# Group statistics about a pivot, and another order of early steps and last moves

### What is the reference?

```python
# x: (8, 256, 128, 128) fp32; n = h*w = 16384 tokens, 16 heads of 16 channels
def gn(v, G=32, eps=1e-5):          # mean and variance over 8 channels x 16384 tokens
    g = v.reshape(B, G, C // G, H, W)
    return ((g - mean(g)) / sqrt(var(g) + eps)).reshape(v.shape)

qkv = einsum('bchw,oc->bhwo', gn(x), w_qkv) + b_qkv
q, k, v = split(qkv.reshape(b, n, 16, 48), 3, axis=-1)
k = layernorm(k, kln_w, kln_b)      # over the 16 channels of a head, std with ddof=1
v = layernorm(v, vln_w, vln_b)
kv = einsum('bnhd,bnhe->bhde', k, v) / n
out = x + einsum('bnhd,bhde->bnhe', q, kv)    # back in the layout of x
```

### What was edited?

The mean of the first 24 units becomes a pivot, averaged over the group by one matmul. First deviation and mean square about the pivot are averaged for the first 24 units, then for the last 8, each pair of values in one matmul; VectorE combines both shares into minus the variance. Other units stand before VectorE's two early moves (13 and 22 instead of 14 and 26). TensorE now does early steps 0 to 14, instead of 0 to 13 and then 14 between the two matmuls, ahead of the last averaging matmul of half 1, and 11 warm-up matmuls instead of 13 stand ahead of the first one of half 0. In ScalarE's second to last loop step the last step's moves out of PSUM come first.

```diff
@@ -51,7 +51,7 @@
 EARLY = 2 * len(EARLY_UNITS)
 EARLY_APART = 4
 BIAS_AHEAD = 3
-MOVED_BY_VECTOR = {4: 14, 9: 26}
+MOVED_BY_VECTOR = {4: 13, 9: 22}
 BIASED_BY_POOL = {2: 3}
 
 
@@ -68,6 +68,8 @@
 SCALE_ROWS_AT = CHORE_AT[1:5]
 RELOADED = 22
 KEPT = UNITS - RELOADED
+FIRST_UNITS = 24
+FIRST_SHARE = FIRST_UNITS / UNITS
 AHEAD = 1
 
 Y_SCALE = 64.0
@@ -374,6 +380,13 @@
             i = s % SQS
             return sq[:, i * GT * KV:(i + 1) * GT * KV]
 
+        def pivot_sum(a):
+            return small[:, 8 + a:9 + a]
+
+        def share_sums(a, part):
+            i = 12 + 4 * a + 2 * part
+            return small[:, i:i + 2]
+
         def out_parts(k):
 
 
@@ -594,9 +607,9 @@
                                      scale=gl_inv[:, 2 * m + g:2 * m + g + 1]).then_inc(setup_scaled, 1)
 
             def group_std(a):
-                act.wait_ge(group_sum, 2 * a + 2)
-                nc.scalar.activation(x_scale[:, a:a + 1], small[:, 2 + a:3 + a], ACT.Sqrt,
-                                     scale=1.0 / Y_SCALE ** 2, bias=gn_eps[:, 0:1]).then_inc(std_ready, 1)
+                act.wait_ge(var_ready, a + 1)
+                nc.scalar.activation(x_scale[:, a:a + 1], minus_var[:, a:a + 1], ACT.Sqrt,
+                                     scale=-1.0 / Y_SCALE ** 2, bias=gn_eps[:, 0:1]).then_inc(std_ready, 1)
 
             def normalise(q):
                 u, a = JOBS[q]
@@ -704,14 +717,13 @@
                 if w in SCALE_ROWS_AT:
                     scale_rows(*divmod(SCALE_ROWS_AT.index(w), 2))
                 if w == STEPS - 2:
-                    roots_of_two(w // 2 - 1)
+                    for tiles in LAST_TILES:
+                        move_last(tiles)
                 squares(w)
-                if w >= 2 and w % 2 == 0 and w < STEPS - 2:
+                if w >= 2 and w % 2 == 0:
                     roots_of_two(w // 2 - 1)
                 for q in jobs_at(w):
                     high(q)
-            for tiles in LAST_TILES:
-                move_last(tiles)
             for tiles in LAST_TILES:
                 squares(STEPS - 1, tiles)
             roots(STEPS - 2)
@@ -738,17 +750,34 @@
                         dve.wait_ge(x_in[load], 16)
                     dve.bn_stats(stats[:, a, u, :], first_place(u, a)).then_inc(stats_done, 1)
 
-            def channel_stats(a):
-                dve.wait_ge(stats_done, UNITS * (a + 1))
-                dve.bn_aggr(chan[:, a, :], stats[:, a, :, :]).then_inc(chan_ready, 1)
-
-            def group_mean(a):
-                c = slice(a, a + 1)
-                dve.wait_ge(group_sum, 2 * a + 1)
-                own(dve.tensor_copy(gmean[:, c], small[:, c]))
-                own(dve.tensor_tensor(dev[:, c], chan[:, a, 0:1], gmean[:, c], ALU.subtract))
-                dve.scalar_tensor_tensor(dev2[:, c], dev[:, c], dev[:, c], chan[:, a, 1:2], ALU.mult,
-                                         ALU.add).then_inc(dev_ready, 1)
+            def channel_stats(a, part):
+                units = slice(0, FIRST_UNITS) if part == 0 else slice(FIRST_UNITS, UNITS)
+                dve.wait_ge(stats_done, UNITS * a + units.stop)
+                dve.bn_aggr(chan[:, a, part, :], stats[:, a, units, :]).then_inc(chan_ready, 1)
+
+            def take_pivot(a):
+                dve.wait_ge(group_sum, 3 * a + 1)
+                own(dve.tensor_copy(pivot[:, a:a + 1], pivot_sum(a)))
+
+            def about_pivot(a, part):
+                dve.wait_ge(chan_ready, 2 * a + part + 1)
+                own(dve.tensor_tensor(about[:, a, part, 0:1], chan[:, a, part, 0:1], pivot[:, a:a + 1],
+                                      ALU.subtract))
+                dve.scalar_tensor_tensor(about[:, a, part, 1:2], about[:, a, part, 0:1], about[:, a, part, 0:1],
+                                         chan[:, a, part, 1:2], ALU.mult, ALU.add).then_inc(about_ready, 1)
+
+            def keep_first_share(a):
+                dve.wait_ge(group_sum, 3 * a + 2)
+                own(dve.tensor_scalar(first_share[:, a, :], share_sums(a, 0), FIRST_SHARE, None, ALU.mult))
+
+            def group_variance(a):
+                dve.wait_ge(group_sum, 3 * a + 3)
+                own(dve.scalar_tensor_tensor(both_shares[:, a, :], share_sums(a, 1), 1.0 - FIRST_SHARE,
+                                             first_share[:, a, :], ALU.mult, ALU.add))
+                offset = both_shares[:, a, 0:1]
+                dve.scalar_tensor_tensor(minus_var[:, a:a + 1], offset, offset, both_shares[:, a, 1:2],
+                                         ALU.mult, ALU.subtract).then_inc(var_ready, 1)
+                own(dve.tensor_tensor(gmean[:, a:a + 1], pivot[:, a:a + 1], offset, ALU.add))
 
             def group_scale(a):
                 c = slice(a, a + 1)
@@ -891,11 +920,17 @@
             own(dve.reciprocal(alpha, small[:, 256:256 + 32]))
             own(dve.tensor_scalar(eps_h[:, :], alpha, LN_EPS * W_SCALE * Y_SCALE, None, ALU.mult))
             dve.tensor_scalar(alpha, alpha, W_SCALE, None, ALU.mult).then_inc(setup_alpha, 1)
-            unit_stats(0, range(16, UNITS))
-
-
-            channel_stats(0)
-            group_mean(0)
+            unit_stats(0, range(16, FIRST_UNITS))
+            channel_stats(0, 0)
+            unit_stats(0, range(FIRST_UNITS, FIRST_UNITS + 2))
+            take_pivot(0)
+            about_pivot(0, 0)
+            unit_stats(0, range(FIRST_UNITS + 2, FIRST_UNITS + 4))
+            keep_first_share(0)
+            unit_stats(0, range(FIRST_UNITS + 4, UNITS))
+            channel_stats(0, 1)
+            about_pivot(0, 1)
+            group_variance(0)
             group_scale(0)
             dve.wait_ge(scale_ready, 1)
             for t in range(2):
@@ -913,9 +948,17 @@
                 dve.wait_ge(early_projected, e + 1)
                 dve.tensor_tensor(early_sums(e), pair(e), bias[:, None, :].to_broadcast([P, GT, KV]),
                                   ALU.add).then_inc(early_moved, 1)
-            unit_stats(1, range(done, UNITS))
-            channel_stats(1)
-            group_mean(1)
+            unit_stats(1, range(done, FIRST_UNITS))
+            channel_stats(1, 0)
+            unit_stats(1, range(FIRST_UNITS, FIRST_UNITS + 3))
+            take_pivot(1)
+            about_pivot(1, 0)
+            unit_stats(1, range(FIRST_UNITS + 3, FIRST_UNITS + 6))
+            keep_first_share(1)
+            unit_stats(1, range(FIRST_UNITS + 6, UNITS))
+            channel_stats(1, 1)
+            about_pivot(1, 1)
+            group_variance(1)
             group_scale(1)
 
 
@@ -1009,15 +1052,16 @@
             pe.wait_ge(setup_hi, 3)
             pe.wait_ge(setup_lo, 2)
 
-            def mean_over_group(a):
+            def sum_pivot(a):
                 if a == 0:
                     pe.wait_ge(blocks_made, 3)
-                pe.wait_ge(chan_ready, a + 1)
-                pe.matmul(small[:, a:a + 1], avg, chan[:, a, 0:1], start=True, stop=True).then_inc(group_sum, 1)
-
-            def square_over_group(a):
-                pe.wait_ge(dev_ready, a + 1)
-                pe.matmul(small[:, 2 + a:3 + a], avg, dev2[:, a:a + 1], start=True, stop=True).then_inc(group_sum, 1)
+                pe.wait_ge(chan_ready, 2 * a + 1)
+                pe.matmul(pivot_sum(a), avg, chan[:, a, 0, 0:1], start=True, stop=True).then_inc(group_sum, 1)
+
+            def sum_share(a, part):
+                pe.wait_ge(about_ready, 2 * a + part + 1)
+                pe.matmul(share_sums(a, part), avg, about[:, a, part, :], start=True, stop=True)\
+                  .then_inc(group_sum, 1)
 
             def project(o, u, half_step, t, a, first, last):
 
@@ -1151,19 +1195,23 @@
 
 
 
-            for left, count in ((15, 3), (12, 4), (9, 4), (6, 2)):
+            for left, count in ((15, 3), (12, 4), (9, 4)):
                 pe.wait_ge(stats_done, UNITS - left)
                 unread(count)
-            mean_over_group(0)
-            unread(3)
-            square_over_group(0)
+            sum_pivot(0)
+            unread(1)
+            sum_share(0, 0)
+            unread(2)
+            sum_share(0, 1)
             unread(10)
-            for e in range(EARLY - 2):
+            for e in range(EARLY):
                 project_early(e)
-            mean_over_group(1)
-            project_early(EARLY - 2)
-            square_over_group(1)
-            project_early(EARLY - 1)
+                if e == EARLY - 5:
+                    sum_pivot(1)
+                if e == EARLY - 4:
+                    sum_share(1, 0)
+                if e == EARLY - 2:
+                    sum_share(1, 1)
             project_held(0)
 
             for s in range(STEPS):
```

More of the change, by code:

```diff
@@ L153, in build @@
         stats = sb("stats", [P, HALVES, UNITS, 6], fp32)
-        chan = sb("chan", [P, HALVES, 2], fp32)
-        dev = sb("dev", [P, HALVES], fp32)
-        dev2 = sb("dev2", [P, HALVES], fp32)
+        chan = sb("chan", [P, HALVES, 2, 2], fp32)
+        about = sb("about", [P, HALVES, 2, 2], fp32)
```

(7 more changed lines are left out.)

### What does the profiler show before the change?

How to read it: one execution, slowest core, us unless ns; L and a number is a source line. 1 busy time by engine, 2 the same in 40 slices (tenths; PEclk the granted TensorE clock), 3 DMA queues, 4 the chain that set the end, 5 groups by cost and what they waited for, 6 DMA issues and landing times.

```text
span 327.3 us, 8113 instructions; the slowest of 8 cores (324.4 to 327.3 us)
## 1 busy us (share of the span) xinstructions
PE 305.8 (93%) x3416; PEld 157.7 (48%) x3416; DVE 212.4 (65%) x284; ACT 220.7 (67%) x328; POOL 179.5 (55%) x220
## 2 busy tenths in 40 slices
PE   7971799799999999999999999999899999999996
PEld 7820344354554555555555455554464444444443
DVE  0599699959989999999999999989730000000000
ACT  1032098789979789798986988965416656656655
POOL 4217188327999989999897998996500000000000
PEclk9655899999999999999999999999999999999999
DMA  6999999200202222022220220000005555555555
GB/s 150 295 333 319 329 312 340 84 2 0 66 3 66 68 64 65 6 67 66 66 64 5 66 66 3 4 3 2 2 34 197 211 203 193 213 207 193 208 210 193
DMA packets 17149, 40.73 MB, mean 124 GB/s; under 512 B 2256, under 2 KB 3288, under 8 KB 17112
## 3 DMA queue, kind: packets, MB, share of 16 engines
q1 hardware_dynamic: 16352, 39.77, 36.0%
q10 hardware_dynamic: 760, 0.44, 0.6%
HBM read 23.42 MB, written 16.78 MB: 123 GB/s over the span
## 4 chain that ended last, share of the span: by engine, by line
POOL 35%; PE 27%; DVE 16%; DMA 9%; ACT 4%; SPq 4%; issue 4%; DVEq 0%; ACTq 0%
POOL kv L514 14%; POOL xw L495 8%; DMA xw<-in_x 6%; POOL early L495 6%; PE prod L1108 5%; PE prod L1107 5%; PE prod L1112 5%; DVE stats L739 4%; DVE sigma L837 4%; SPq L404 4%; POOL kv L502 3%; POOL sig_kv L506 3%; PE blend L1107 3%; PE blend L1108 3%; PE blend L1112 3%
## 5 line engine op out<-in xcount | busy, mean ns | idle before, releaser
L647 ACT ACTIVATE sq<-kv 128x960 f32<-128x960 f32 (+1 forms) x65 | 64.0, 986 | 21.6 <-DVE kv L831 21.1
L837 DVE TENSOR_REDUCE sigma<-sq 128x64 f32<-128x960 f32 (+1 forms) x65 | 73.0, 1125 | 0.0
L514 POOL TENSOR_TENSOR kv<-kv,sig_kv 128x512 f32<-128x512 f32 x62 | 65.6, 1061 | 8.4 <-DVE sig_kv L844 8.4
L495 POOL TENSOR_TENSOR xw<-ys,xw 128x512 f16<-128x512 f32 (+1 forms) x41 | 47.1, 1150 | 22.5 <-ACT xw L617 14.9
L669 ACT ACTIVATE kv<-prod,shift,out_scale 128x512 f32<-128x512 f32 (+1 forms) x42 | 32.3, 772 | 21.3 <-PE prod L1112 21.3
L1026 PE MATMUL prod<-w_hi,xw 128*128 128x480 f16 x112 | 41.2, 367 | 0.6 <-POOL early L495 0.6
L1028 PE MATMUL prod<-w_hi,xw 128*128 128x480 f16 x112 | 41.0, 366 | 0.0
L1027 PE MATMUL prod<-w_lo,xw 128*128 128x480 f16 x112 | 41.0, 366 | 0.0
L831 DVE TENSOR_TENSOR kv<-prod,bias 128x960 f32<-128x960 f32 x31 | 35.1, 1131 | 0.5 <-PE prod L1028 0.4
L739 DVE BATCH_NORM_STATS2 stats<-xw 128x6 f32<-128x512 f32 x41 | 25.6, 681 | 11.8 <-DMA xw<-in_x 11.8
L611 ACT ACTIVATE ys<-xw,y_shift,y_scale 128x512 f32<-128x512 f32 x38 | 30.3, 801 | 0.0
(11 more groups left out here) (206 smaller groups left out, 573.0 us busy)
## 6 DMA issues: line engine op xcount, KB each, us to landing
out<-kv SPq DMA_DIRECT2D x63, 256.0 KB, 2.0
xw<-in_x SPq DMA_DIRECT2D x20, 512.0 KB, 18.5
early<-in_x SPq DMA_DIRECT2D x11, 512.0 KB, 3.7
kv<-in_x SPq DMA_DIRECT2D x10, 512.0 KB, 19.9
kv<-in_x SPq DMA_DIRECT2D x3, 256.0 KB, 8.9
early<-in_w_qkv SPq DMA_DIRECT2D x1, 384.0 KB, 7.1
early<-in_w_qkv ACTq DMA_DIRECT2D x1, 384.0 KB, 7.7
xw<-in_x SPq DMA_DIRECT2D x1, 256.0 KB, 21.6
```

What stands on the lines that cost most here:

```text
L495: nc.gpsimd.tensor_tensor(y_lo(u, a)[:, tok], ys[:, q % YS, tok], y_hi(u, a)[:, tok], ALU.subtract).then_inc(split_ready, 1)
L514: nc.gpsimd.tensor_tensor(v, v, sig_kv[:, s % SIGS, :, :, None].to_broadcast([P, GT, HEADS, D]), ALU.mult).then_inc(v_scaled, 1)
L647: nc.scalar.activation(squares_at(s).rearrange("p (t h j) -> p t h j", t=GT, j=J)[:, tiles, :, :], kv[:, s % KVS, tiles, :, 0:J], ACT.Squa ...
L837: dve.tensor_reduce(sigma[:, s % SIGS, tiles, :], squares_at(s).rearrange("p (t h j) -> p t h j", t=GT, j=J)[:, tiles, :, :], AX.X, ALU.ad ...
```

### How fast was the old version?

| what | us |
|---|---|
| median of 3 runs (327.18 to 328.31) | 327.79 |
| the profiled execution's own time | 329.02 |
| its span on the slowest core (core 1) | 327.3 |
| spans of the eight cores | 324.4 to 327.3 |
| busy: PE 305.8, DVE 212.4, ACT 220.7, POOL 179.5 | |
| 34 to 41 us: busy DVE 5.16, PE 5.31, ACT 0.73 | of 7.00 |
| 41 to 60 us: busy DVE 17.96, PE 18.72, ACT 16.16, POOL 15.04 | of 19.00 |
| 76 to 157 us: busy DVE 77.17, ACT 71.84, POOL 75.44 | of 81.00 |

### What was expected?

The prediction took VectorE to set the pace before the main loop, with no slack after: 3.2 us late at the first root, 2.7 after the second half, so 327.8 + 2.7 = 330.5 us, range 328.2 to 332.0.

### What happened to the run time?

The kernel now needs 8.9% more time.

| | median, us | executions | over the kernel before, 95% interval |
|---|---|---|---|
| before, same session | 327.99 (327.18 to 328.85) | 5 | 1 |
| changed | 357.31 (356.58 to 357.61) | 5 | 1.0889 (1.0864 to 1.0915) |

A session is a set of executions made together on one chip. Predicted were 330.5 us, 328.2 to 332.0. The changed kernel is far slower than that. The profiled execution took 356.98 us, its span on the slowest core (core 7) is 355.2 us, and the eight spans are 352.3 to 355.2 us, on both dies alike.

What follows compares the result with a forecast made beforehand.

Steps and rivals of the forecast that it cites:

- VectorE waits for the pivot: Before the loop, first half: pivot comes at about 36.0 us, VectorE there near 33; first root near 42.5, 3.2 us late.
- The tail of the first half: From the aggregate's start to ScalarE's root, first half: estimated 1.8 us instead of 2.63, 0.8 saved.
- The tail of the second half: From the aggregate's start to ScalarE's root, second half: estimated 1.8 us instead of 3.3, 1.5 saved.
- VectorE gets back 0.6 us of idle time in the second half: Second half's statistics, before the loop: VectorE recovers 0.6 us of idle time against its added work.
- the stretch between the roots: Second half: VectorE adds 1.65 us, gets back 0.6 of idle and 1.5 of chain; lateness goes from 3.2 to 2.7 us.
- added work: VectorE, per half, ahead of the last units: an aggregate of 24 units and five small operations, about 1.65 us.
- A delay at the loop's start reaches the end: From the statistics to the loop and through it, the chain of waits has no slack, so the 2.7 us reach the end.
- Putting ScalarE's last moves out of PSUM first gains nothing: At the end: VectorE stands before its last inversion until 232.19 us for GpSimd's product, sums of squares behind; no gain.

### Why was the prediction wrong?

The measured 357.3 us are two losses, 29.3 us in all where 2.7 were predicted. The larger, 22 us, is a stretch of 161 us at a granted clock of 0.81, from 52 us to 213 us, on all eight cores. Here the prediction failed first: it took the clock as it was before and had no term for it. The 22 us are not shown to belong to the change by itself. The same kernel, unaltered, took 335.5 and 335.4 us in two later sessions on two chips, ten executions without the 0.81. But in the session of the 357 us the kernel before took 328.0 us in five executions without it, which points to a part of the change in it there. What set it off stays open: the clock's fall and second rise alone, put into the kernel before by 4.3 us of added VectorE work, brought 334.2 us and no 0.81, and the changed kernel itself had fall and second rise on most cores in both later sessions, without it.

What 0.81 costs can be read: the loop took 181.0 us instead of 160.9, because TensorE, which had slack there, became the bound. The chain of waits went from 27% on TensorE to 89%. The Trainium skill, page "TensorE: Matmul & The Clock Gate", part 1, "Seeing it yourself", tells of a peak-current limiter that takes a die to 13/16 of the clock once three of its cores run dense matmuls, and holds it while the load lasts. The level agrees: 13/16 is 0.8125, and the windows show 0.81. The rest differs here: the ten later executions ran the same matmuls on all eight cores and never showed it, and in the trace that did, the level ended after 160.7 to 161.1 us on every core in the middle of the loop, with the same matmuls going on at 1.00.

The smaller loss is the change's own: 7.6 us in the second session of the changed kernel (335.5 against 327.9 us, clock 1.00 in the loop) and 7.1 in its third (335.4 against 328.3). The prediction had 2.7 us, so it would have been too low by 4.4 to 4.9 us even so. Point by point:

- **VectorE waits for the pivot (the group mean of the first 24 units), since TensorE's warm-up matmuls stand before the matmul that gives it: right.** Predicted were a pivot at 36.0 us, read by VectorE near 33 otherwise, and a first root 3.2 us late. Measured: a wait of 3.1 to 4.1 us, and a root 3.7 us later in the mean over the cores. With the pivot's matmul ahead of the warm-up the kernel took 331.3 us, against 334.45 us with the wait left in and TensorE kept busy.
- **What TensorE does meanwhile was not looked at.** It stood idle for 3.8 us and its clock fell to 0.5. With sixteen more warm-up matmuls in that stretch the kernel took 334.45 us, 6.0 above the kernel before in its session, against 7.1 and 7.6 with the stretch idle: that gave back 1.1 to 1.5 us.
- **The tail of the first half, from the last aggregate of the statistics to ScalarE's root, saves 0.8 us: nearly right, and most of it given back.** It is 1.74 us on the slowest core (1.95 on most), 1.8 estimated, 2.63 before. But VectorE's inverse of that root began 0.80 us after the root's start, where it was 0.30 (39.31 to 39.61 us). This was so in every kernel with the new order; what it comes from stays open.
- **The tail of the second half saves 1.5 us: too large by 0.8.** In the second session it took 2.53 us instead of the 1.8 estimated (3.25 before), as one small operation of VectorE took 1.00 us instead of 0.22, beside an operation of GpSimd (below). In the session at 0.81 the GpSimd operation came a little later and hit VectorE's next one instead (1.14 us instead of 0.15): the root came after 2.12 us, but its inverse 1.05 us after the root.
- **VectorE gets back 0.6 us of idle time in the second half: wrong, and of the change's own loss the step that failed most.** That idle time, a wait for loads, was nearly the slowest core's alone (0.9 us there, 0.3 on one other, none on six): from first to second root that core needed 28.1 us before the change and the other seven 26.6 to 27.1. And VectorE got a new wait: its two moves of early sums out of PSUM now come after fewer units, and TensorE had not finished the steps they move. In the second session it waited 0.2 to 1.2 us at the first move and 1.2 us at the second, on every core; with TensorE kept busy and its clock up, nothing at the first and 1.1 us at the second. For the stretch between the roots the prediction had 0.5 us less; measured were 3.0 us more, and 2.2 us more with the clock kept up. The 2.2 us add up from 1.1 at the second move, 0.5 at the late inverse of the first root and 1.45 of added work (1.65 predicted), less 0.7 saved in the tail and 0.15 of idle time won back in the mean. All this is read from the traces; no run put the moves back alone.
- **A delay at the loop's start reaches the end: right.** The loop took 160.9 us instead of 160.7, and the rest 95.1 us in every kernel.
- **Putting ScalarE's last moves out of PSUM first gains nothing: right at 1.00, and it costs at 0.81.** In the second session VectorE's sum that the root needs ended at 238.65 us and the root began at 238.69; at 0.81 the root came 1.5 us after the sum (below).

The second half's tail at clock 1.00 (the changed kernel, second session, core 5), timeline of VectorE, ScalarE and GpSimd:

```profile
72.97 0.37 DVE L756 BATCH_NORM_AGGREGATE chan<-stats 128x2 f32<-128x48 f32 x1
...
74.29 1.16 POOL L508 TENSOR_TENSOR xw<-ys,xw 128x512 f16<-128x512 f32 x1 [3.15 <-ACT xw L630]
74.46 1.00 DVE L778 SCALAR_TENSOR_TENSOR minus_var<-both_shares 128x1 f32<-128x1 f32 x1
...
75.50 0.29 ACT L611 ACTIVATE x_scale<-minus_var,gn_eps 128x1 f32<-128x1 f32 x1 [1.28 <-DVE minus_var L778]
```

The waits of VectorE there, 54 to 80 us (in total, times, longest, us):

```profile
DVE early L949 <- PE prod L1072: 2.4, 2, 1.2
```

VectorE's operation on one column ends at 75.46 us, with GpSimd's at 75.45; in the first half, with GpSimd idle, the same instruction took 0.22 us. The Trainium skill, page "SBUF — State Buffer", section "SBUF: two separate sides", says that VectorE with two SBUF inputs and GpSimd share a pair of ports by an exclusive lock, and that the one that starts later is blocked to the end of the earlier, where the GpSimd operation reads SBUF. The trace agrees to 0.01 us.

At 0.81 the last moves stand in the way. ScalarE's timeline of the changed kernel in the first session, core 7; VectorE's sum that the root needs had ended at 257.36 us:

```profile
257.45 0.57 ACT L648 ACTIVATE kv<-prod 128x480 f32<-128x480 f32 x1 [0.84 <-PE prod L1072]
257.92 1.00 ACT L660 ACTIVATE sq<-kv 128x960 f32<-128x960 f32 x1
258.82 0.30 ACT L666 ACTIVATE sigma<-sigma 128x128 f32<-128x128 f32 x1
```

The moves wait for TensorE's last projections, and the squares and the root stand behind them: 1.5 us, read from this trace; no run put the moves back alone.

### What carries over to other kernels?

A value that one engine sends round through another in the middle of its own stream costs the whole backlog of the other: look at what stands in the second engine's queue before the new step, and what the second engine then has to do while the first catches up. Read an idle time that you mean to win back on all cores, and move a consumer earlier only as far as its producer is done. When a time is far off and the granted clock of all cores is low in a long stretch, run the unaltered kernel again before any explanation: an altered one without the low clock proves nothing by itself.

### What did the runs show of the hardware?

- A granted clock of 0.81, on all eight cores of both dies from within about a microsecond of 52 us of each span, for 160.7 to 161.1 us, in the trace of one session; the mean clocks of all five executions there were 0.86 to 0.88, and in none of ten later ones of the same kernel under 0.93. It ended while TensorE stayed fully busy.
- With an idle stretch of TensorE of 3.8 us the clock fell to 0.5 before it came back to 1.00; this cost 1.1 to 1.5 us of the changed kernel's time.
- An operation of VectorE on a single column took 1.00 us instead of 0.22 beside an operation of GpSimd that had begun 0.17 us earlier, on every core; with the pivot's matmul ahead of the warm-up another one took 1.1 us instead of 0.22 in the same way.
- VectorE read ScalarE's root 0.5 us later than before (0.80 instead of 0.30 us after its start) in the first half of every kernel with the new order; what it comes from is open.
